# Attention kernel: two pairs' probabilities added up ahead of the denominators, and the value sums of one key block issued behind the fourth score

## The chip, the cores and the metric

The kernel runs on one core of a Trainium2 chip. The metric is the device time of one execution in microseconds (us); lower is better. Engines are named as in the profile: PE is TensorE, DVE is VectorE, ACT is ScalarE, POOL is GpSimd, SP is the engine whose queue issues the DMAs.

## What is computed

A layer-normed causal attention with 16 heads of 32 dimensions on an input of 4 x 2048 x 512, followed by a gated feed-forward layer. The attention, cut to what matters here:

```python
q, k, v = x @ Wq, x @ Wk, x @ Wv           # 4 batches, 16 heads of 32
scores = q k^T * tril                      # a masked score is 0, not minus infinity
attn = softmax(scores / T ** 0.5)          # so later keys weigh exp(0 - max) each
out = (attn @ v) @ Wo
```

For every query the kernel needs a row maximum, the exponentials of its allowed scores, their product with v (the value sums), and their plain sum (the denominator).

## The kernel before

The program has three stages. `project` makes q, k and v (to about 616 us), `attend` is the attention (616 to about 2780 us), `conclude` is the rest. Only `attend` changes.

**Steps, pairs and groups.** Heads are worked on four at a time (HG = 4, 128 partitions), and queries in chunks of 512 (CH). A step is one chunk c = 0 to 3 of one group of heads of one batch; 4 chunks x 4 groups of heads x 4 batches make 64 steps. A step needs the key blocks (128 keys) up to its own chunk. They go in pairs: a step has 2(c + 1) pairs, each with two key blocks ("half" 0 and 1). Four steps make 20 pairs, and 16 such groups of 20 make 320 pairs. I write (c, j) for pair j of a step of chunk c: (0,0), (0,1), (1,0) to (1,3), (2,0) to (2,5), (3,0) to (3,7), then (0,0) again. The last two pairs of a step lie on the diagonal: their blocks are 512, 384, 256 and 128 queries wide, all other blocks 512.

**What one pair costs each engine.** PE, in the order written in `_(pe)`: eight scores (`take_scores`, L921, one for each half and head, into three PSUM banks in turn), each with a "tile" ahead of it (`max_tile`, L940: raw scores of a later step, for its row maxima), then `tops` of the pair before for both halves (L976, value sums, 8 products on 32 columns of the array), then `bottoms` of the pair before that (L988, denominators: a column of ones against the summed probabilities, 16 products of 128 queries). ACT takes the exponentials of the scores into `probs` (L868). DVE takes the maximum of each tile (`take_max`, L764 masked and L767 whole), reads the sums (L803, L806), and once in a step `weigh_later`, `read_top` and `invert`. POOL zeroes the diagonal blocks (`select`, L705, one for each half of a diagonal pair) and adds half 1 of `probs` onto half 0 (`add_pair`, L714, two instructions of two heads each, once `tops` has read both), so that `bottoms` runs once for a pair. Once in a step it multiplies the value sums with the inverse denominators (`divide`, L728) and splits the result (`att_low`, L732).

**What sets the order.** Each engine runs its own list in program order and waits on semaphores. The tiles, sums and the few other users of the side banks (`ps_side`, SIDES = 4 banks in turn) are laid out by `side_plan`: `plan[p][q]` holds what PE issues around score q of pair p; spot 2HG comes after the scores, spot 2HG + 1 after the value sums. PE may issue a side product only when the one four before it has been read, mostly by DVE. POOL's list for loop p is: `att_low` and `divide` of steps that ended 7 and 6 pairs ago, `select` of pair p, `add_pair(p - 1)`, `count_later`. So `add_pair` of one pair stands ahead of `select` of the next pair but one.

Of the kernel before, what the change touches and what calls it, by code (L numbers as in the profile page):

```python
# [337 lines left out]
EVENS, ODDS = 3, 3  # L338
# [24 lines left out]
def side_plan(starts):  # L363
# [42 lines left out]
    for p in range(pairs):  # L406
# [16 lines left out]
    plan.append([[use("sum", steps - 1, p)] for p in (pairs - 2, pairs - 1)])  # L423
# [4 lines left out]
def attend(nc, qk_scr, v_scr, v_after, att_scr):  # L428
# [51 lines left out]
    with ctx:  # L480
# [9 lines left out]
        packed_weight = sb("packed_weight", [P, CH // DH])  # L490
        packed_later = sb("packed_later", [P, CH // DH])
# [6 lines left out]
        att_out = sb("att_out", [P, 2, 2, CH], F32R)  # L498
# [20 lines left out]
        tops_done, pair_summed = sem("tops_done"), sem("pair_summed")  # L519
        side_ready, side_read, weight0_ready = sem("side_ready"), sem("side_read"), sem("weight0_ready")  # L520
        neg_max_ready, nm_hi_ready, nm_stored = sem("neg_max_ready"), sem("nm_hi_ready"), sem("nm_stored")
        weight_packed, packed_later_ready = sem("weight_packed"), sem("packed_later_ready")
# [4 lines left out]
        att_stored = [sem(f"att_stored{p}") for p in range(2)]  # L527
# [4 lines left out]
        def _(sp):  # L532
# [35 lines left out]
            def pack_weight(s):  # L568

                sp.wait_ge(weight0_ready, s + 1)  # L570
                if s:
                    sp.wait_ge(packed_later_ready, s)
                for h in range(HG):
                    sp.dma_start(packed_weight[h * DH:(h + 1) * DH, :], weight0[h * DH:h * DH + 1, s % 2])\
                        .then_inc(weight_packed, 16)

            def pack(s):

                sp.wait_ge(bottom_read, starts[s + 1])
# [19 lines left out]
            def store(s):  # L599
# [4 lines left out]
                sp.dma_start(dst.rearrange("w p t -> p w t"), att_out[:, s % 2].bitcast(F32)).then_inc(att_stored[s % 2], 16)  # L604
# [11 lines left out]
            for p in range(PAIRS):  # L616
# [15 lines left out]
                for s in ended(p, 8):  # L632
                    store(s)
                for s in ended(p, 5):
                    spread_inverse(s)
                for s in ended(p, 4):
                    store_inverse(s)
                for s in ended(p, 3):
                    pack(s)
            for s in range(STEPS_):  # L640
                if last_pair(s) + 3 >= PAIRS:
                    pack(s)
                if last_pair(s) + 4 >= PAIRS:
                    store_inverse(s)
                if last_pair(s) + 5 >= PAIRS:
                    spread_inverse(s)
                if last_pair(s) + 8 >= PAIRS:
                    store(s)
            for s in att_stored:
                sp.wait_ge(s, 16 * STEPS_ // 2)  # L650

        @block.gpsimd
        def _(pool):
# [62 lines left out]

            def count_later(s):

                pool.wait_ge(weight_packed, 16 * HG * (s + 1))
                if s:  # L720
                    pool.wait_ge(packed_sum_ready, s)
                pool.tensor_tensor(packed_later[:, :], packed_weight[:, :], count[:, s % TC], ALU.mult)\
# [7 lines left out]
            def att_low(s):  # L730
                pool.wait_ge(att_hi_ready, s + 1)
                pool.tensor_tensor(att_out[:, s % 2, 1], quotient[:, :], att_out[:, s % 2, 0].bitcast(F32), ALU.subtract)\  # L732
                    .then_inc(att_lo_ready, 1)

            for p in range(PAIRS + 1):
                for s in ended(p, 7):
                    att_low(s)
                for s in ended(p, 6):
# [5 lines left out]
                if p:  # L744
                    add_pair(p - 1)
                for s in begun(p, 2):
                    count_later(s)
            for s in range(STEPS_):
                if starts[s] + 2 > PAIRS:
                    count_later(s)  # L750
                if last_pair(s) + 6 > PAIRS:
                    divide(s)
                if last_pair(s) + 7 > PAIRS:
# [3 lines left out]
        def _(dve):  # L757
# [37 lines left out]

            def add_sums(u):
# [3 lines left out]
                if p == starts[s]:  # L800
# [27 lines left out]
            def invert(s):  # L828
                dve.wait_ge(packed_loaded, 16 * HG * (s + 1))
                dve.wait_ge(packed_later_ready, s + 1)  # L830
                nc.vector.tensor_tensor(packed_sum[:, :], packed[:, :], packed_later[:, :], ALU.add).then_inc(packed_sum_ready, 1)
# [758 lines left out]
```

## Time and profile before

| | us |
|---|---|
| median of 3 runs | 3313.14 (3312.77 to 3314.31) |
| the profiled execution, its own time | 3319.45 |
| its span, first to last instruction | 3317.7 |
| PE busy | 3147.6 |
| DVE busy | 2278.5 |
| POOL busy | 1971.2 |
| ACT busy | 1489.6 |

Busy is the time in which at least one instruction of the engine ran, over the whole span. The three stages have different limits, so the shares of the span say little about `attend`; for that the rows further down take one group of 20 pairs by itself.

### The profile page before, as it was taken

The page shows a single profiled execution, that of the slowest core. Times are in us where ns is not written, and L with a number is a line of the kernel's source. Part 1 is how long each engine was busy: PE and PEld are TensorE (multiplying, and loading weights), DVE is VectorE, ACT ScalarE, POOL GpSimd, SP SyncE. Part 2 cuts the span into 40 slices and gives each one's busy share as a digit, 9 for nine tenths or more (in the row PEclk, how much of TensorE's full clock was granted, in tenths as well). Part 3 has the DMA queues.
Part 4 walks back from the last instruction along what each step waited for, and adds up shares of the span by engine and source line. Part 5 has one row for each costly group of instructions (what it writes and reads, how often), then busy time and mean ns, then how long its engine had stood idle before and what let it go on. Part 6 is the DMA issues. An engine that isn't in the chain of part 4 may idle for free. (4 is left out here: it accounts for less than half of the span.)

```text
span 3317.7 us, 67360 instructions
## 1 busy us (share of the span) xinstructions
PE 3147.6 (95%) x24876; PEld 2144.0 (65%) x24876; DVE 2278.5 (69%) x5629; ACT 1489.6 (45%) x3153; POOL 1971.2 (59%) x1527
## 2 busy tenths in 40 slices
PE   7999999899999999999999999999999994699997
PEld 6888888556666666666665666666666651188886
DVE  5344342787777787777777777778777741278888
ACT  2222222355555565555565555555555551011111
POOL 0000000567777776777777767776777673079999
PEclk9999999799999999999999999999999997899999
DMA  5455454623333242233332422333314114154542
GB/s 183 173 188 182 174 195 160 134 61 98 83 79 88 59 109 73 70 97 80 82 89 56 111 72 70 99 79 83 87 54 104 40 34 146 65 195 167 186 156 92
DMA packets 254357, 360.99 MB, mean 109 GB/s; under 512 B 54452, under 2 KB 91316, under 8 KB 253544
## 3 DMA queue, kind: packets, MB, share of 16 engines
q1 hardware_dynamic: 254056, 357.00, 36.5%
q8 instruction: 186, 3.05, 0.4%
q14 instruction: 115, 0.94, 0.1%
HBM read 219.00 MB, written 134.75 MB: 107 GB/s over the span
## 5 line engine op out<-in xcount | busy, mean ns | idle before, releaser
L868 ACT ACTIVATE probs<-ps_scores 128x512 f32<-128x512 f32 (+3 forms) x2560 | 1182.4, 543 | 894.6 <-PE ps_scores L921 846.2
L714 POOL TENSOR_TENSOR probs<-probs 128x1024 f32<-128x1024 f32 (+2 forms) x640 | 1231.4, 1945 | 345.6 <-PE ps_top L976 345.6
L940 PE MATMUL ps_side<-k_stack,q_stack 96*128 96x512 f32 (+3 forms) x2560 | 978.3, 396 | 41.4 <-DVE nm_lo L779 15.7
L767 DVE TENSOR_REDUCE maxima<-ps_side 128x1 f32<-128x512 f32 x1536 | 991.6, 683 | 20.7 <-PE ps_side L940 10.1
L921 PE MATMUL ps_scores<-q_stack,k_stack 98*128 98x512 f32 (+3 forms) x2560 | 944.2, 386 | 8.5 <-ACT probs L868 7.2
L940 PEld LDWEIGHTS ps_side<-k_stack,q_stack 96*128 96x128 f32 x2560 | 489.9, 192 | 265.3 <-DVE maxima L767 102.2
L921 PEld LDWEIGHTS ps_scores<-q_stack,k_stack 98*128 98x128 f32 x2560 | 480.4, 189 | 161.5 <-ACT probs L868 71.1
L976 PE MATMUL ps_top<-probs,v_in 128*32 128x512 f32 (+3 forms) x5120 | 538.1, 538 | 0.0
L764 DVE CUSTOM_DVE_ANT_0 ps_side<-ps_side,mask_qk 128x128 f32<-128x128 f32 (+3 forms) x1024 | 496.8, 495 | 24.1 <-PE ps_side L940 15.0
L988 PEld LDWEIGHTS ps_side<-probs,one_of 128*32 128x32 f32 x9216 | 261.7, 111 | 161.9 <-issue 125.2
L988 PE MATMUL ps_side<-probs,one_of 128*32 128x128 f32 x9216 | 314.5, 275 | 8.8 <-POOL probs L714 8.8
L806 DVE TENSOR_TENSOR bottom<-ps_side,bottom 128x128 f32<-128x128 f32 x256 | 74.7, 292 | 334.5 <-PE ps_side L988 334.5
L152 POOL TENSOR_TENSOR var_eps<-moments,eps 128x4 f32<-128x4 f32 x16 | 3.2, 201 | 498.2 <-DVE moments L179 498.2
L976 PEld LDWEIGHTS ps_top<-probs,v_in 128*32 128x32 f32 x5120 | 134.4, 109 | 245.4 <-issue 129.3
L306 PE MATMUL ps_mm<-xT_hi,w_hi 128*128 128x512 f32 x512 | 202.9, 396 | 5.0 <-DVE w_lo L212 5.0
L306 PE MATMUL ps_mm<-xT_hi,w_lo 128*128 128x512 f32 x512 | 200.2, 391 | 0.0
L306 PE MATMUL ps_mm<-xT_lo,w_hi 128*128 128x512 f32 x512 | 199.9, 390 | 0.0
L262 ACT ACTIVATE qk_out<-ps_mm 128x512 fp32r<-128x512 f32 x128 | 76.6, 599 | 271.8 <-PE ps_mm L306 271.8
L174 DVE BATCH_NORM_STATS2 stats<-x_in 128x6 f32<-128x512 f32 x64 | 39.6, 681 | 230.2 <-DMA x_in<-in_L_attn_x 230.2
L705 POOL TENSOR_SCALAR_AFFINE_SELECT probs<-probs 128x512 f32<-128x512 f32 x256 | 159.7, 640 | 43.9 <-ACT probs L868 42.7
L1519 PE MATMUL ps_y<-wg_hi,attT 128*128 128x512 f32 x512 | 169.4, 392 | 3.6 <-PEq L1053 2.6
L200 DVE TENSOR_TENSOR qk_out<-ps_mm,qk_out 128x512 fp32r<-128x512 f32 x128 | 85.7, 687 | 90.8 <-ACT qk_out L262 89.0
(163 smaller groups left out, 3670.8 us busy)
## 6 DMA issues: line engine op xcount, KB each, us to landing
qk_scr<-qk_out SPq DMA_DIRECT2D x128, 512.0 KB, 2.8
q_stack<-qk_scr SPq DMA_DIRECT2D x192, 256.0 KB, 5.9
k_stack<-qk_scr SPq DMA_DIRECT2D x192, 256.0 KB, 4.6
x_in<-in_L_attn_x SPq DMA_DIRECT2D x32, 1024.0 KB, 10.1
att_scr<-att_out SPq DMA_DIRECT2D x64, 512.0 KB, 3.0
attT<-att_scr SPq DMA_DIRECT2D x32, 1024.0 KB, 8.0
v_scr<-v_out SPq DMA_DIRECT2D x64, 256.0 KB, 2.0
v_in<-v_scr SPq DMA_DIRECT2D x16, 1024.0 KB, 5.7
```

Of the source, the lines that this page charges most:

```text
L200: nc.vector.tensor_tensor(qk_out[:, k, 1], ps_mm[:, k % BANKS], qk_out[:, k, 0].bitcast(F32), ALU.subtract).then_inc(qk_lo_ready, 1)
L306: last = nc.tensor.matmul(ps_mm[:, k % BANKS], lhsT, rhs, start=(c == 0 and t == 0), stop=(c == KC - 1 and t == 2))
L705: pool.affine_select(out=block, in_=block, compare_op=ALU.is_ge, fill=0.0, base=0, pattern=[[0, HG], [1, P]], channel_multiplier=-1).then_ ...
L714: pool.tensor_tensor(probs[:, one, hs, w0:CH], probs[:, one, hs, w0:CH], probs[:, other, hs, w0:CH], ALU.add).then_inc(pair_summed, 1)
L764: nc.vector.tensor_tensor_reduce(scores, scores, mask_qk[:, CH - width:CH], 1.0, FAR, ALU.add, ALU.max, to).then_inc(side_read, 1)
L767: nc.vector.tensor_reduce(to, scores, AX.X, ALU.max).then_inc(side_read, 1)
L868: nc.scalar.activation(probs[:, probs_buffer(p, half), h, w0:CH], ps_scores[:, n % BANKS, w0:CH], ACT.Exp, scale=SCALE).then_inc(probs_rea ...
L921: nc.tensor.matmul(ps_scores[:, n % BANKS, w0:CH], k_stack[0:STACK, par, h, j * P:(j + 1) * P], q_stack[0:STACK, c, h, w0:CH], start=True, ...
L940: nc.tensor.matmul(ps_side[:, u.bank, 0:width], q_stack[0:QK_ROWS, c, h, tb * P:(tb + 1) * P], k_stack[0:QK_ROWS, par, h, sc * CH:sc * CH ...
L976: last = nc.tensor.matmul(ps_top[rows, w0:CH], v_in[:, par, j, rows], probs[:, probs_buffer(p, half), h, w0:CH], start=(j == 0), stop=(p = ...
L988: last = nc.tensor.matmul(ps_side[h * DH:(h + 1) * DH, u.bank, 0:P], one_of[:, tb], probs[:, probs_buffer(p, 0), h, tb * P:(tb + 1) * P], ...
L1519: last = nc.tensor.matmul(ps_y[:, m % 2], attT[:, n % 2, a, c, (m % RT) * P:(m % RT + 1) * P], w[:, 0, c], start=(c == 0 and t == 0), stop ...
```

## The change

What it does, part by part:

- `add_two`: the sums of two neighbouring pairs of a step are added up, heads 0 and 1 by POOL, heads 2 and 3 by DVE. `bottoms` then runs once for two pairs, at the end of every even pair, four pairs behind (it was once for every pair, two behind).
- `probs` has 5 + 3 buffers in place of 3 + 3. To make room, `att_out` has one buffer in place of two.
- On PE each score stands ahead of its side product (it stood behind it), and `tops(p - 1, 0)` stands behind score 3 and its side product. Only `tops(p - 1, 1)` is left at the end of the pair.
- `pack`, `store_inverse`, `spread_inverse`, `invert`, `divide`, `att_high`, `att_low` and `store` of a step come one pair later. `packed_weight` and `packed_later` have two buffers, so `count_later` no longer waits for `invert` of the step before.

The diff, cut to its core (the first `add_two` is POOL's, the second DVE's):

```diff
-EVENS, ODDS = 3, 3
+EVENS, ODDS = 5, 3
...
-        if p >= 2:
-            spots[2 * HG + 1].append(use("sum", max(s for s in range(steps) if starts[s] <= p - 2), p - 2))
+        if p >= 4 and p % 2 == 0:
+            spots[2 * HG + 1].append(use("sum", max(s for s in range(steps) if starts[s] <= p - 4), p // 2 - 2))
...
+            def add_two(p):
+
+                w0 = slot(p, 0)[4]
+                one, other = probs_buffer(p - 1, 0), probs_buffer(p, 0)
+                pool.wait_ge(pair_summed, 2 * p + 1)
+                pool.tensor_tensor(probs[:, one, 0:2, w0:CH], probs[:, one, 0:2, w0:CH], probs[:, other, 0:2, w0:CH],
+                                   ALU.add).then_inc(two_summed[0], 1)
...
             for p in range(PAIRS + 1):
+                for s in ended(p, 8):
+                    att_low(s)
                 for s in ended(p, 7):
-                    att_low(s)
-                for s in ended(p, 6):
                     divide(s)
                 if p < PAIRS:
                     for half in range(2):
...
                 if p:
                     add_pair(p - 1)
+                if p and p % 2 == 0:
+                    add_two(p - 1)
...
+            def add_two(p):
+
+                w0 = slot(p, 0)[4]
+                one, other = probs_buffer(p - 1, 0), probs_buffer(p, 0)
+                dve.wait_ge(pair_summed, 2 * p + 2)
+                nc.vector.tensor_tensor(probs[:, one, 2:4, w0:CH], probs[:, one, 2:4, w0:CH], probs[:, other, 2:4, w0:CH],
+                                        ALU.add).then_inc(two_summed[1], 1)
...
             for p in range(PAIRS):
                 for s in ended(p, 2):
                     read_top(s)
+                if p >= 4 and p % 2 == 0:
+                    add_two(p - 3)
...
                 if h == 0 and half == 0 and p >= EVENS:
-                    act.wait_ge(side_ready, SUMS[p - EVENS].number + 1)
+                    if p % 2:
+                        act.wait_ge(side_ready, SUMS[(p - EVENS) // 2].number + 1)
+                    else:
+                        for part in two_summed:
+                            act.wait_ge(part, (p - EVENS) // 2 + 1)
...
             for p in range(PAIRS):
                 for q in range(2 * HG):
+                    take_scores(p, q // HG, q % HG)
                     for u in plan[p][q]:
                         use_side(u)
-                    take_scores(p, q // HG, q % HG)
+                    if q == HG - 1 and p >= 1:
+                        tops(p - 1, 0)
                 for u in plan[p][2 * HG]:
                     use_side(u)
                 if p >= 1:
-                    tops(p - 1, 0)
                     tops(p - 1, 1)
                 for u in plan[p][2 * HG + 1]:
                     bottoms(u)
```

Three places in the order of instructions. The first is PE's list from the start of pair (2,5) to the value sums in the middle of (3,0) (L921 or L945 scores, L940 or L964 tiles, L976 or L1000 value sums, L988 or L1013 denominators, L952 or L976 the product that spreads the first maxima). Before:

```order
L921 MATMUL ps_scores<-q_stack,k_stack 128x128
L952 MATMUL ps_side<-nm_rows,pick 128x512
L976 MATMUL ps_top<-probs,v_in 32x512 x4
L976 MATMUL ps_top<-probs,v_in 32x384 x4
L988 MATMUL ps_side<-probs,one_of 32x128 x16
L940 MATMUL ps_side<-k_stack,q_stack 128x512
L921 MATMUL ps_scores<-q_stack,k_stack 128x512
```

The same place now, the end of an odd diagonal pair and the start of the pair behind it:

```order
L964 MATMUL ps_side<-k_stack,q_stack 128x384
L976 MATMUL ps_side<-nm_rows,pick 128x512
L1000 MATMUL ps_top<-probs,v_in 32x384 x4
L945 MATMUL ps_scores<-q_stack,k_stack 128x512
L964 MATMUL ps_side<-k_stack,q_stack 128x512
```

The 16 denominator products are gone from the odd pair, and half of the value sums stands earlier, behind the fourth score.

The second place is POOL's list at the end of a step of chunk 3, the last two pairs of it on the diagonal (L714 or L713 `add_pair`, L705 or L704 `select`, L728 or L735 `divide`, L732 or L739 `att_low`, L721 now `add_two`). Before:

```order
L728 TENSOR_TENSOR quotient<-top,quotient 128x512
L714 TENSOR_TENSOR probs<-probs 128x1024 x2
L732 TENSOR_TENSOR att_out<-quotient,att_out 128x512
L705 AFFINE_SELECT probs<-probs 128x4x128 x2
L714 TENSOR_TENSOR probs<-probs 128x1024 x2
L705 AFFINE_SELECT probs<-probs 128x4x128 x2
L714 TENSOR_TENSOR probs<-probs 128x2x384 x2
```

Now:

```order
L735 TENSOR_TENSOR quotient<-top,quotient 128x512
L704 AFFINE_SELECT probs<-probs 128x4x128 x2
L713 TENSOR_TENSOR probs<-probs 128x1024 x2
L721 TENSOR_TENSOR probs<-probs 128x1024
L739 TENSOR_TENSOR att_out<-quotient,att_out 128x512
L704 AFFINE_SELECT probs<-probs 128x4x128 x2
L713 TENSOR_TENSOR probs<-probs 128x2x384 x2
```

Between the `select` of the first diagonal pair and that of the second there stood two adds; now there stand three adds and an `att_low`.

The third place is DVE's list at the start of an even pair, (3,2) (L801 `weigh_later` of the pair before, L810 now `add_two`, L776 and L773 maxima). Now:

```order
L801 SCALAR_TENSOR_TENSOR later_v<-ps_side,v_after,weight 128x128 x3
L810 TENSOR_TENSOR probs<-probs 128x2x256
L776 TENSOR_REDUCE maxima<-ps_side 128x1
L773 ISA ps_side,maxima<-ps_side,mask_qk 128x512
L773 ISA maxima 128x1
```

Ahead of the maxima of every even pair there is an add that reads `probs` twice; all maxima of the pair are queued behind it.

## Rows read from the trace of the kernel before

**Rows 1.** The page: busy time by engine, and the granted clock in 40 slices

```profile
PE 3147.6 (95%) x24876; PEld 2144.0 (65%) x24876; DVE 2278.5 (69%) x5629; ACT 1489.6 (45%) x3153; POOL 1971.2 (59%) x1527
...
PEclk9999999799999999999999999999999997899999
```

**Rows 2.** Windows of the ninth group: us, then busy (count) of PE, PEld, DVE, ACT, POOL

```profile
1693.10:1704.03 10.93, 10.86 (x117) 7.68 (x116) 8.41 (x23) 6.39 (x17) 7.76 (x9) 1.00 0.99 216
...
sum 132.88, PE 130.41 PEld 82.69 DVE 103.58 ACT 77.78 POOL 97.05; mean PE 32.60 PEld 20.67 DVE 25.90 ACT 19.44 POOL 24.26
```

**Rows 3.** Waits from 420 to 2650 us: total us, times, longest

```profile
POOL probs L714 <- PE ps_top L976: 325.8, 154, 8.6
...
PEld ps_side L940 <- DVE maxima L767: 101.0, 316, 0.5
```

**Rows 4.** PE in pair (3,2), in order of time: start, us

```profile
1784.95 0.40 PE L921 MATMUL ps_scores<-q_stack,k_stack 98*128 98x512 f32 x1
1785.18 0.40 PE L940 MATMUL ps_side<-k_stack,q_stack 96*128 96x512 f32 x1
...
1788.70 1.92 PE L976 MATMUL ps_top<-probs,v_in 128*32 128x512 f32 x16
1790.44 1.06 PE L988 MATMUL ps_side<-probs,one_of 128*32 128x128 f32 x32
```

**Rows 5.** PE in pairs (2,5) and (3,0), in order of time

```profile
1765.34 0.39 PE L921 MATMUL ps_scores<-q_stack,k_stack 98*128 98x256 f32 x1
...
1770.74 0.40 PE L921 MATMUL ps_scores<-q_stack,k_stack 98*128 98x512 f32 x1
...
1772.67 0.40 PE L921 MATMUL ps_scores<-q_stack,k_stack 98*128 98x512 f32 x1
...
1774.98 0.86 PE L976 MATMUL ps_top<-probs,v_in 128*32 128x256 f32 x16
```

**Rows 6.** POOL in the same stretch, in order of time

```profile
1764.66 4.70 POOL L714 TENSOR_TENSOR probs<-probs 128x1024 f32<-128x1024 f32 x2 [0.74 <-PE ps_top L976]
1769.32 1.28 POOL L728 TENSOR_TENSOR quotient<-top,quotient 128x512 f32<-128x512 f32 x1
1770.55 1.22 POOL L705 TENSOR_SCALAR_AFFINE_SELECT probs<-probs 128x512 f32<-128x512 f32 x2
...
1784.36 2.38 POOL L714 TENSOR_TENSOR probs<-probs 128x1024 f32<-128x1024 f32 x1 [6.36 <-PE ps_top L976]
```

**Rows 7.** POOL's groups by shape: busy us, mean ns of one, idle before

```profile
L714 POOL TENSOR_TENSOR probs<-probs 128x1024 f32<-128x1024 f32 x384 | 907.4, 2384 | 265.5 <-PE ps_top L976 265.5
...
L705 POOL TENSOR_SCALAR_AFFINE_SELECT probs<-probs 128x512 f32<-128x512 f32 x256 | 159.7, 640 | 43.9 <-ACT probs L868 42.7
...
L728 POOL TENSOR_TENSOR quotient<-top,quotient 128x512 f32<-128x512 f32 x64 | 81.8, 1278 | 56.9 <-DMA quotient<-inv_scr 56.8 <-issue 0.2
```

**Rows 8.** DVE's groups by shape

```profile
L806 DVE TENSOR_TENSOR bottom<-ps_side,bottom 128x128 f32<-128x128 f32 x256 | 74.7, 292 | 334.5 <-PE ps_side L988 334.5
...
L212 DVE TENSOR_TENSOR w_lo<-w_raw,w_hi 128x2048 fp32r<-128x2048 f32 x3 | 6.7, 2288 | 0.6 <-ACT w_hi L252 0.6
```

**Rows 9.** DVE in pair (3,3): two maxima of 512 columns back to back

```profile
1796.30 1.28 DVE L767 TENSOR_REDUCE maxima<-ps_side 128x1 f32<-128x512 f32 x2
```

**Rows 10.** POOL and DVE in the last stage, in order of time

```profile
3106.82 1.29 POOL L1388 TENSOR_TENSOR gated<-gate,bc_in 128x512 f32<-128x512 f32 x1
...
3107.70 0.95 DVE L1419 TENSOR_TENSOR gated<-gated,x 128x512 f32<-128x512 f32 x1
...
3108.06 1.74 POOL L1380 TENSOR_TENSOR x_beta<-x,beta 128x512 f32<-128x512 f32 x1
```

**Rows 11.** The DVE instruction of rows 10 over all 64: min/median/max ns

```profile
L1419 DVE TENSOR_TENSOR gated<-gated,x x64: 679/1178/1682, 2929.0 to 3307.4; 128x512 f32<-128x512 f32 x64
```

**Rows 12.** PE at the end of attend, in the time line

```profile
2764.07 2.79 PE L988 MATMUL ps_side<-probs,one_of 128*32 128x128 f32 x48 [2.98 <-POOL probs L714]
```

**Rows 13.** The window behind that wait: columns as in rows 2, then clock

```profile
2764.00:2767.30 3.30, 2.79 (x48) 2.37 (x48) 0.68 (x3) 0.00 (x0) 1.29 (x2) 0.50 0.00 0
```

More of the change, by code:

```diff
@@ L419, in side_plan @@
         spots[2 * HG] += [use("spread", s) for s in first] + [use("behind", s) for s in second]
-        if p >= 2:
-            spots[2 * HG + 1].append(use("sum", max(s for s in range(steps) if starts[s] <= p - 2), p - 2))
+        if p >= 4 and p % 2 == 0:
+            spots[2 * HG + 1].append(use("sum", max(s for s in range(steps) if starts[s] <= p - 4), p // 2 - 2))
         plan.append(spots)
-    plan.append([[use("sum", steps - 1, p)] for p in (pairs - 2, pairs - 1)])
+    plan.append([[use("sum", steps - 1, pairs // 2 - n)] for n in (2, 1)])
     assert turned == steps
@@ L518, in attend @@
         scores_ready, probs_ready, probs_selected = sem("scores_ready"), sem("probs_ready"), sem("probs_selected")
[L519 removed]
+        tops_done, pair_summed, two_summed = sem("tops_done"), sem("pair_summed"), [sem(f"two_summed{n}") for n in range(2)]
         side_ready, side_read, weight0_ready = sem("side_ready"), sem("side_read"), sem("weight0_ready")
         neg_max_ready, nm_hi_ready, nm_stored = sem("neg_max_ready"), sem("nm_hi_ready"), sem("nm_stored")
[L522 removed]
+        weight_packed, packed_later_ready = [sem(f"weight_packed{p}") for p in range(2)], sem("packed_later_ready")
         top_read, bottom_read, packed_loaded = sem("top_read"), sem("bottom_read"), sem("packed_loaded")
@@ L526, in attend @@
         att_ready, att_hi_ready, att_lo_ready = sem("att_ready"), sem("att_hi_ready"), sem("att_lo_ready")
-        att_stored = [sem(f"att_stored{p}") for p in range(2)]
+        att_stored = sem("att_stored")
         block = ctx.enter_context(nc.Block())
@@ L799, in add_sums @@
                 dve.wait_ge(side_ready, u.number + 1)
-                if p == starts[s]:
+                if 2 * p == starts[s]:
                     if s >= 2:
@@ L846, in _ @@
                     if q == 2 * HG:
-                        for s in ended(p, 4):
+                        for s in ended(p, 5):
                             invert(s)
-            for spot in plan[PAIRS]:
+            for p, spot in zip((PAIRS - 3, PAIRS - 1), plan[PAIRS]):
+                add_two(p)
                 for u in spot:
@@ L902, in _ @@
                     if q == 3:
-                        for s in ended(p, 7):
+                        for s in ended(p, 8):
                             att_high(s)
@@ L980, in bottoms @@
             def bottoms(u):
-                p = u.tile
+                p = 2 * u.tile
                 w0 = slot(p, 0)[4]
                 wait_bank(u)
-                pe.wait_ge(pair_summed, 2 * p + 2)
+                for part in two_summed:
+                    pe.wait_ge(part, u.tile + 1)
                 for tb in range(w0 // P, RT):
```

65 lines of the change are left out of this document (32 added, 33 removed).

## The prediction

> **What bounds the kernel now.** I read the page first. PE is busy for 95% of the span at full clock [rows 1], which says that PE time is what counts, but not how much of it is work. The only stage that changes is `attend`, 16 groups of 20 pairs. Windows over one group show 132.9 us, with PE busy 130.4, DVE 103.6 and POOL 97.1 [rows 2]. The busy time of PE hides short waits, since its matmuls are pipelined and overlap. So I price PE's work by the distance from one start to the next. A score or tile of 512 columns takes 0.235 us (1784.95 to 1785.18), narrower ones in proportion; the value sums of a full pair 1.74 (1788.70 to 1790.44) and its 16 denominator products 1.06 [rows 4]. In a group that is 32 us of scores, 32 of tiles, 17 x 1.74 = 30 of value sums (34 key blocks' worth of 512 queries), 18 x 1.06 = 19 of denominators (16 full pairs and four half ones) and some 4.5 of the small products of a step: 117.5 us. The other 15.4 us are waits of a few tenths, mostly for side banks that DVE has yet to read: two maxima of 512 columns take DVE 1.28, so about 0.6 each [rows 9], while PE makes a score and a tile in 0.47. The wait list shows that as many short waits [rows 3]. POOL is far from its limit: it waits for the value sums often [rows 3].
>
> **The change, part by part, for one group of 132.9 us.**
>
> *Denominators on PE.* 18 full sets of 16 products become 10 (six full couples of pairs and four diagonal ones). That takes off 8 x 1.06 = 8.5 us, all of it PE time. PE's own work is then 109.0 us.
>
> *Value sums behind the fourth score.* No instruction is added. DVE gets 0.87 us to catch up in the middle of the pair, where it was idle at the end. This can recover between nothing and the 15.4 us. The odd diagonal pairs lie behind narrow exponentials and gain too. I take a little under half, 7 us, since pairs with `weigh_later` and `read_top` fill DVE almost wholly.
>
> *POOL's adds.* An instruction of 1024 elements per partition takes 907.4/384 = 2.36 us; the four diagonal adds have 512 elements, for which the nearest row is `divide` with 1.28 [rows 7]. That is 6 x 2.36 + 4 x 1.28 = 19.3 us, so POOL has 116.4 us of work in a group.
>
> *DVE's adds.* No row of `attend` has them. The nearest is an add of two SBUF operands of 2048 elements, 2.29 us, and one of 512 takes 0.68 when undisturbed [rows 8, 11]: 1.2 for 1024 elements, 0.7 for 512. Six and four of them are 10 us, less ten reads of sums at 0.29 [rows 8]: DVE has 110.7 us.
>
> *The port between the two.* In the last stage a DVE add of the same kind starts while POOL is in an add that ends at 3108.06 + 0.05. It takes 0.95 instead of 0.68, and POOL's next add, which starts back to back, takes 1.74 instead of 1.29 [rows 10]; over 64 such adds DVE's duration runs from 0.68 to 1.68 [rows 11]. So each waits for the other's current instruction, and DVE gets its turn at POOL's next boundary. The Trainium skill ("SBUF — State Buffer", Who interferes with whom) says that a DVE instruction with two SBUF inputs contends with a POOL instruction that reads SBUF and that the later one blocks until the first ends; the trace agrees. By that rule the two halves of the add do not run side by side. Were they free of each other, the 6 us below would be about 1 and the 11.8 about 8.5 (three times 1.1 less), and the sum -6 a group, 3219 us in place of 3352. In the sum: each DVE add holds POOL up by about its own length, 1.1 or 0.5, so POOL's 116.4 becomes up to 125. And DVE waits up to 2.36 before it starts.
>
> *What DVE's wait costs PE.* DVE issues its add at the start of an even pair. POOL begins `add_pair` when the last value sums of the pair before are done: at that moment or a little earlier. So at the starts of (1,0), (1,2), (2,2), (3,2) and (3,6) DVE finds the port taken, waits 1.5 to 2.3 and then adds for 0.6 to 1.1: about 3 us in which it reads no tile. The four side banks and the value sums cover 2.9 us (four scores, four tiles, 0.87 of value sums), and the first read takes another 0.6. From there the pair runs at DVE's rate. I get 0.7 to 2.0 per place, 6 us together. At the other even starts POOL is at a boundary, or the wait is inside the stall below.
>
> *The late `select`.* This is the largest term. `tops` of the second diagonal pair needs its `select`. Today in (2,5) and (3,0): POOL starts the full `add_pair` at 1764.66, then 4.7 of it, `divide`, and both selects end by 1771.8; PE wants them at 1774.98 [rows 5, 6]. After the change, from the same 1764.66: 4.7 of `add_pair`, 2.36 of `add_two`, 1.1 held up by DVE's half (which waits for that very `add_pair` and so finds POOL's `add_two` begun), 0.6 of `select`: 1773.4. PE now wants half 0 behind the fourth score: pair (2,5) takes 5.40 - 1.06 = 4.3 and the four scores with tiles 1.93, so it is there at 1771.6 [rows 5]. That is a stall of 1.9 even with POOL on time. It holds at the end of chunks 1, 2 and 3; not of chunk 0, where the adds ahead are short. I followed POOL's list through a group with these durations. At the end of chunk 1 it is on time: 1.9. At the end of chunk 2 it comes 1.8 late out of (2,3) and has both selects of (2,4) still ahead: 4.6. At the end of chunk 3 `att_low` (1.28) stands in the list too and POOL is 0.8 late: 4.0. Two small waits at the first diagonal pair behind them make 1.3. Together 11.8 us.
>
> *Costed at nothing.* `count_later` no longer waits for `invert`: POOL waited there while its next add was not due either. The shift of `divide` and the rest by a pair: inverse and store land within a pair of 6 us, and the sums have buffers. The fetch of `probs` buffers by ACT: `two_summed` is three pairs old when asked for. If that cover is gone, each costs what POOL is late, up to 2 us a step.
>
> **The sum.** -8.5 - 7 + 6 + 11.8 = +2.3 us per group, 16 groups: +37. The end of `attend` has one more add before the last denominators, +2. The profiled execution took 3319.45 with a span of 3317.7, 0.2% over the median of 3313.14; the difference is taken on the median: **3352 us**, 1.2% slower.
>
> **Rivals.**
>
> *POOL's work alone is the limit (faster).* If DVE keeps up and the waits of PE vanish nearly wholly, a group takes POOL's 125 us plus some 4 in which POOL must wait at (1,0) and (1,1). That is 129, 3.9 less than now, so 62 less in all: 3250. For it: POOL and PE are close in work, 125 against 109, and a stall of PE gives the late engines time. Against it: POOL waits for PE in a few places now by as much as 6.36 [rows 6], and that can't be filled ahead.
>
> *The stated saving comes through (faster).* Only PE's products and half of its waits count, and no select is late: 16 x (8.5 + 2) = 168 less, 3145. Against it is the chain of 1764.66: it would need DVE's half to be free and POOL's third add to be hidden. With POOL at 125 this can't go under 125 x 16, which is 3190 in all.
>
> *The clock falls in the stalls (slower by more).* PE waited 2.98 us at the end of `attend` for POOL's adds, and the next 3.3 us were granted 0.50, that is 1.2 GHz [rows 12, 13]. Two stalls of over 4 us a group could do that 32 times, at up to 1.7 us each: 54 more, 3406. Against it: POOL has 3 us in hand behind two of the three stalls.
>
> *Gains and stalls cancel.* 3307 to 3320, if a DVE add slips in ahead of POOL's at half of the places (6 becomes 3.5).
>
> **How the numbers follow.** My forecast has 0.46, POOL's limit 0.31, the saving in full 0.05, the clock 0.10, and no change 0.08. A measurement of this kernel can tell about 0.2%. The range leaves out the full saving and the far end of the clock: 3235 to 3410. Mine alone would be 3325 to 3385, from the bound on the waits recovered (7 +- 2) and on the selects. Slower 0.56, same 0.08, faster 0.36.
>
> **What would show it.** In the changed profile PE should wait for POOL's `select` at the value sums, some three times a group by 2 to 5 us: a few hundred us that stand nowhere now, about 190 in all. POOL's adds should have a mean over 2.4, with a group of them near 3.4. DVE's `add_two` of 1024 elements should take 2 to 3.5 in the mean, not 1.2. POOL's waits for value sums should fall from 326 to under 200. I am wrong if the waits at `select` are under 1 us: then POOL got there earlier than I followed. I am wrong the other way if DVE's adds come between POOL's without waiting.

## The result: 3752.6 us, 13% slower

The changed kernel takes 3752.56 us (median of 4 runs, 3735.38 to 3754.5), the kernel before 3313.61 (4 runs, 3312.77 to 3314.31): ratio 1.1313, 95% interval 1.128 to 1.1347. The forecast was 3352 with a range up to 3410. The direction was right, the size was not: 439 us in place of 39.

### The profile after

The page, busy time by engine and the granted clock in 40 slices, against [rows 1]:

```profile
PE 3289.4 (88%) x20780; PEld 2086.6 (56%) x20780; DVE 2888.8 (77%) x5629; ACT 1535.0 (41%) x3153; POOL 2361.4 (63%) x1687
...
PEclk9999997999998999899899999999899897689999
```

PE has 4096 instructions less and is busy for longer. DVE gained 610 us of busy time with the same number of instructions, where I had costed 160 additions less 160 reads at some 110. The first place to look is therefore DVE.

The ninth group in a window, against [rows 2] (us, then busy and count of PE, PEld, DVE, ACT, POOL, then clock):

```profile
1910.29:2070.28 159.99, 140.47 (x1004) 79.33 (x1001) 140.19 (x281) 80.84 (x172) 122.68 (x79) 0.93 0.28 68
```

160.0 us in place of 132.9, and 160.7 in the mean over the groups. POOL's 122.7 lies within my bound of 125. DVE's 140.2 does not fit its 110.7.

DVE and POOL by shape (busy us, mean ns of one, idle before), against [rows 7, 8]:

```profile
L713 POOL TENSOR_TENSOR probs<-probs 128x1024 f32<-128x1024 f32 x384 | 955.0, 2507 | 356.8 <-PE ps_top L1000 356.6
...
L810 DVE TENSOR_TENSOR probs<-probs 128x1024 f32<-128x1024 f32 x96 | 445.0, 4635 | 8.5 <-POOL probs L713 8.5
...
L721 POOL TENSOR_TENSOR probs<-probs 128x1024 f32<-128x1024 f32 x96 | 229.0, 2386 | 0.0
...
L810 DVE TENSOR_TENSOR probs<-probs 128x512 f32<-128x512 f32 x64 | 153.3, 2396 | 1.8 <-POOL probs L713 1.8
...
L848 DVE TENSOR_TENSOR packed_sum<-packed,packed_later 128x16 f32<-128x16 f32 x64 | 99.7, 1558 | 3.2 <-DMA packed<-bottom 3.2
```

DVE's additions of 1024 elements have a mean of 4.64 us; I had 1.1 of work and up to 2.4 of wait. The same view of before has this row for the small sum:

```profile
L831 DVE TENSOR_TENSOR packed_sum<-packed,packed_later 128x16 f32<-128x16 f32 x64 | 19.4, 303 | 10.3 <-DMA packed<-bottom 9.5
```

`packed_sum`, an operation of 16 elements that the change does not touch but that also reads two SBUF operands, went from 0.30 to 1.56 us. I had not costed it. All 160 additions of DVE in one row, minimum, median and maximum in ns:

```profile
L810 DVE TENSOR_TENSOR probs<-probs x160: 679/2686/17317, 647.7 to 3197.5; 128x1024 f32<-128x1024 f32 x96, 128x512 f32<-128x512 f32 x64
```

The longest takes 17.3 us. 30 of the 160 take over 3.6 us, more than one POOL addition and their own work, and these 30 hold 257 of the 598 us. The waits from 628 to 3170 us (total, times, longest), against [rows 3]:

```profile
POOL probs L713 <- PE ps_top L1000: 475.8, 188, 9.3
...
PE ps_side L964 <- DVE maxima L776: 99.7, 72, 5.9
...
PE ps_side L970 <- DVE maxima L773: 82.6, 30, 5.1
...
PE ps_top L1000 <- POOL probs L704: 39.1, 30, 2.1
```

PE's longest waits in these rows are for DVE's maxima, up to 5.9 us. The wait for `select`, my largest term with some 190 us, is 39. POOL waits more for the value sums than before, 476 us, and not under 200.

One of these places in order of time, pair (2,4) of the ninth group. POOL:

```profile
1988.03 0.22 POOL L729 TENSOR_TENSOR packed_later<-packed_weight,count 128x16 f32<-128x16 f32 x1
1988.21 1.29 POOL L739 TENSOR_TENSOR att_out<-quotient,att_out 128x512 fp32r<-128x512 f32 x1
1989.46 4.66 POOL L713 TENSOR_TENSOR probs<-probs 128x1024 f32<-128x1024 f32 x2
1994.07 0.64 POOL L704 TENSOR_SCALAR_AFFINE_SELECT probs<-probs 128x512 f32<-128x512 f32 x1
1999.26 0.64 POOL L704 TENSOR_SCALAR_AFFINE_SELECT probs<-probs 128x512 f32<-128x512 f32 x1 [4.55 <-ACT probs L892]
```

DVE:

```profile
1988.57 7.21 DVE L810 TENSOR_TENSOR probs<-probs 128x1024 f32<-128x1024 f32 x1
1995.71 0.28 DVE L773 CUSTOM_DVE_ANT_0 ps_side<-ps_side,mask_qk 128x128 f32<-128x128 f32 x1
```

PE:

```profile
1986.90 1.06 PE L1000 MATMUL ps_top<-probs,v_in 128*32 128x512 f32 x8
...
1996.11 0.48 PE L970 MATMUL ps_side<-ident,neg_max 128*128 128x128 f32 x1 [4.84 <-DVE maxima L773]
...
1999.13 1.88 PE L1000 MATMUL ps_top<-probs,v_in 128*32 128x512 f32 x8
```

DVE's addition begins at 1988.57, while POOL is in `att_low`. By the prediction it would get its turn at 1989.5. It does not, nor at the boundary between the two adds near 1991.8, nor at 1994.1. POOL's `select` ends at 1994.71, POOL goes idle, and 1.07 us later DVE is done: 6.1 us of waiting. No tile is read meanwhile, and PE stands for 4.84 us. Then PE runs slowly, as the windows show (the column ahead of the last two is the clock):

```profile
1987.90:1991.30 3.40, 3.37 (x21) 1.55 (x17) 3.37 (x4) 2.07 (x4) 3.40 (x4) 1.00 0.00 0
1991.30:1996.10 4.80, 0.00 (x0) 0.00 (x0) 4.80 (x4) 0.49 (x1) 3.41 (x3) 0.78 0.00 0
1996.10:2001.80 5.70, 5.69 (x49) 3.52 (x49) 4.20 (x19) 1.74 (x4) 1.30 (x2) 0.59 0.10 37
```

The granted clock was 1.00 before the stall and 0.59 over the 5.7 us after it, most of them at 1.2 GHz. The eight products of one half block, 1.06 us at 1986.90, took 1.88 at 1999.13. Over `attend` the clock is 0.91 (628 to 3170 us); before it was 0.99. So the stall is paid twice, and a slow PE holds back POOL's next addition as well.

The Trainium skill ("SBUF — State Buffer", Who interferes with whom) says of the shared pair of ports that whoever comes later is blocked for the whole of the other's instruction. The trace agrees for one instruction, `att_low` up to 1989.50, and goes beyond it here: DVE was passed over at three boundaries at which a POOL instruction ended. The measurement decides.

### The profile page after: what moved, and what is told of

It is laid out like the page before. It is cut to its first block and busy times, and to the rows that moved or that the text cites. A ratio compares the mean times of both kernels' runs of the same rounds, so it can differ in the third digit from the quotient of the medians.

```text
span 3752.7 us, 59004 instructions
## 1 busy us (share of the span) xinstructions
PE 3289.4 (88%) x20780; PEld 2086.6 (56%) x20780; DVE 2888.8 (77%) x5629; ACT 1535.0 (41%) x3153; POOL 2361.4 (63%) x1687
## 5 line engine op out<-in xcount | busy, mean ns | idle before, releaser
L892 ACT ACTIVATE probs<-ps_scores 128x512 f32<-128x512 f32 (+3 forms) x2560 | 1211.6, 535 | 1194.6 <-PE ps_scores L945 1182.4
L713 POOL TENSOR_TENSOR probs<-probs 128x1024 f32<-128x1024 f32 (+2 forms) x640 | 1284.6, 2028 | 476.6 <-PE ps_top L1000 476.3
L964 PE MATMUL ps_side<-k_stack,q_stack 96*128 96x512 f32 (+3 forms) x2560 | 1007.0, 410 | 191.6 <-DVE maxima L776 99.7
L776 DVE TENSOR_REDUCE maxima<-ps_side 128x1 f32<-128x512 f32 x1536 | 995.5, 680 | 82.3 <-PE ps_side L964 80.1
L945 PE MATMUL ps_scores<-q_stack,k_stack 98*128 98x512 f32 (+3 forms) x2560 | 1018.3, 417 | 11.6 <-ACT probs L892 9.2
L945 PEld LDWEIGHTS ps_scores<-q_stack,k_stack 98*128 98x128 f32 x2560 | 499.8, 200 | 522.2 <-ACT probs L892 292.4
L964 PEld LDWEIGHTS ps_side<-k_stack,q_stack 96*128 96x128 f32 x2560 | 521.8, 204 | 383.4 <-DVE maxima L776 186.4
L1000 PE MATMUL ps_top<-probs,v_in 128*32 128x512 f32 (+3 forms) x5120 | 644.2, 578 | 39.5 <-POOL probs L704 39.1
L810 DVE TENSOR_TENSOR probs<-probs 128x1024 f32<-128x1024 f32 (+1 forms) x160 | 598.3, 3739 | 10.3 <-POOL probs L713 10.3
L773 DVE CUSTOM_DVE_ANT_0 ps_side<-ps_side,mask_qk 128x128 f32<-128x128 f32 (+3 forms) x1024 | 493.8, 492 | 70.4 <-PE ps_side L964 67.8
L721 POOL TENSOR_TENSOR probs<-probs 128x1024 f32<-128x1024 f32 (+1 forms) x160 | 310.9, 1943 | 0.0
L704 POOL TENSOR_SCALAR_AFFINE_SELECT probs<-probs 128x512 f32<-128x512 f32 x256 | 172.1, 686 | 142.9 <-ACT probs L892 142.8
L1013 PEld LDWEIGHTS ps_side<-probs,one_of 128*32 128x32 f32 x5120 | 178.3, 130 | 110.6 <-issue 72.0
L1013 PE MATMUL ps_side<-probs,one_of 128*32 128x128 f32 x5120 | 206.7, 313 | 26.5 <-DVE probs L810 26.5
L1000 PEld LDWEIGHTS ps_top<-probs,v_in 128*32 128x32 f32 x5120 | 105.2, 111 | 219.1 <-ACT probs L892 126.4
```

Of the source, the lines that this page charges most:

```text
L713: pool.tensor_tensor(probs[:, one, hs, w0:CH], probs[:, one, hs, w0:CH], probs[:, other, hs, w0:CH], ALU.add).then_inc(pair_summed, 1)
L721: pool.tensor_tensor(probs[:, one, 0:2, w0:CH], probs[:, one, 0:2, w0:CH], probs[:, other, 0:2, w0:CH], ALU.add).then_inc(two_summed[0], 1)
L773: nc.vector.tensor_tensor_reduce(scores, scores, mask_qk[:, CH - width:CH], 1.0, FAR, ALU.add, ALU.max, to).then_inc(side_read, 1)
L776: nc.vector.tensor_reduce(to, scores, AX.X, ALU.max).then_inc(side_read, 1)
L810: nc.vector.tensor_tensor(probs[:, one, 2:4, w0:CH], probs[:, one, 2:4, w0:CH], probs[:, other, 2:4, w0:CH], ALU.add).then_inc(two_summed[ ...
L892: nc.scalar.activation(probs[:, probs_buffer(p, half), h, w0:CH], ps_scores[:, n % BANKS, w0:CH], ACT.Exp, scale=SCALE).then_inc(probs_rea ...
```

## The experiments

All ratios are to the kernel before on the same chip. "A group" is the time of 20 pairs, from the first score of a group to that of the next, as a mean over the 15 groups that have a next one; "a pair" is measured likewise, from its first score to that of the next pair.

### The order of PE alone, and the additions with one operand

`order_only` is the kernel before with nothing but PE's new order:

```diff
                 for q in range(2 * HG):
+                    take_scores(p, q // HG, q % HG)
                     for u in plan[p][q]:
                         use_side(u)
-                    take_scores(p, q // HG, q % HG)
+                    if q == HG - 1 and p >= 1:
+                        tops(p - 1, 0)
...
-                    tops(p - 1, 0)
                     tops(p - 1, 1)
```

> The kernel before with one part of the change: each score ahead of its side product and the first half of the value sums behind the fourth score; denominators, adds and buffers as before. If the port is to blame for the loss, this part is harmless and gives back some of PE's short waits: 3200 to 3290 us. If the new place of the value sums costs (they ask POOL's select earlier), it is slower than 3313, up to 3400.

Measured: 3309.83 us (10 runs), ratio 0.9982 (0.9972 to 0.9991). Both ranges that I gave were missed. A group takes 133.8 in place of 134.1 us in the mean, and even that comes mostly from the first group (143.2 in place of 146.8); the median group takes 133.0 in place of 132.9. So of the 7 us a group that I expected from recovered waits, none came in a group of the middle. With 0.2% under the kernel before, it is the fastest kernel of this study that computes everything.

`one_operand` takes away what, if the port is the cause, makes DVE's addition wait: its second SBUF operand. It has a maximum of the same 1024 or 512 elements in its place, and so leaves heads 2 and 3 of every second pair out of the denominators:

```diff
-                nc.vector.tensor_tensor(probs[:, one, 2:4, w0:CH], probs[:, one, 2:4, w0:CH], probs[:, other, 2:4, w0:CH],
-                                        ALU.add).then_inc(two_summed[1], 1)
+                nc.vector.tensor_reduce(two_max[:, 0:2], probs[:, one, 2:4, w0:CH], AX.X, ALU.max).then_inc(two_summed[1], 1)
```

> The changed kernel with DVE's add of two heads replaced by a maximum over the same elements of one buffer, so DVE reads one operand from SBUF and not two (heads 2 and 3 of the second pair are left out of the denominators). DVE's instruction then is as long (1.2 us) but should not need the port. Port theory: its duration is 1.2 us always, the stalls of PE go and the time falls to 3150 to 3320. Theory that POOL's extra add and the late select are the cost: POOL's work is as before, so it stays above 3600.

Measured: 3541.9 us, ratio 1.0694 (1.0663 to 1.0724): 211 us back, but 227 over before remain, and the time lies between the two ranges. DVE by shape shows what still waits:

```profile
L848 DVE TENSOR_TENSOR packed_sum<-packed,packed_later 128x16 f32<-128x16 f32 x64 | 287.0, 4485 | 8.3 <-DMA packed<-bottom 7.9
...
L811 DVE TENSOR_REDUCE two_max<-probs 128x2 f32<-128x1024 f32 x96 | 116.5, 1213 | 22.1 <-POOL probs L714 22.1
```

The stand-in takes 1.21 us, as I had sized the addition by its work. The sum of 16 elements, still with two SBUF operands, now takes 4.5 us in the mean. The wait had moved, and so this run alone did not show what the port costs.

### All second additions on POOL

`all_pool` is the whole kernel with all four heads of `add_two` on POOL (two instructions) and none on DVE.

> The changed kernel with all four heads of the second add on POOL and none on DVE. POOL has 19 us more work in a group of 20 pairs, 136 us in all. Port theory: no long DVE wait any more, the time is POOL's, 16 x 136 to 16 x 145 in attend, that is 3360 to 3500, and so faster than the changed kernel in spite of more work on POOL. POOL-work theory: slower than the changed kernel, 3850 or more.

Measured: 3847.53 us, ratio 1.1611 (1.159 to 1.1632). It is slower than the change, with no DVE addition in `attend` at all, and so the 3360 to 3500 of the port theory was wrong and the other theory's 3850 nearly met. But `packed_sum` still reads two operands. `packed_sum` in this kernel, minimum, median and maximum:

```profile
L851 DVE TENSOR_TENSOR packed_sum<-packed,packed_later x64: 165/5600/23770, 669.1 to 3297.1; 128x16 f32<-128x16 f32 x64
```

The same 16 elements take from 0.165 to 23.8 us, beside a POOL that has more work.

### No second SBUF operand on DVE in attend

`no_port` is `one_operand` with `packed_sum` likewise down to one operand; `all_pool_no_port` does that to `all_pool`. Both leave the later keys' share out of the denominators as well.

```diff
-                nc.vector.tensor_tensor(packed_sum[:, :], packed[:, :], packed_later[:, s % 2], ALU.add).then_inc(packed_sum_ready, 1)
+                nc.vector.tensor_reduce(packed_sum[:, :], packed[:, :].rearrange("p (n o) -> p n o", o=1), AX.X, ALU.max)\
+                    .then_inc(packed_sum_ready, 1)
```

> The one-operand kernel in which packed_sum too reads one operand on DVE (the share of the later keys is left out of the denominators as well). Now no DVE instruction in attend reads SBUF twice. In the one-operand kernel packed_sum, 16 elements wide, took 287 us in all and up to 15. If those waits are what is left of the loss, the time falls from 3542 to 3330 to 3400, and the pairs (2,1), (2,5) and (0,0) lose their 4 to 6 us. If the rest is POOL's list and the late select, it stays above 3480.

> All four heads of the second add on POOL, and packed_sum with one operand (the later keys' share left out of the denominators). No DVE instruction of attend reads SBUF twice, so what this loses against the kernel before is POOL's work of 136 us in a group and the selects behind it. Port theory: 3420 to 3520, far under the 3848 of the same kernel with packed_sum's two operands. If POOL's work was the cost there: 3750 or more.

Measured: `no_port` 3340.22 us, ratio 1.0077 (1.006 to 1.0094); `all_pool_no_port` 3587.85, ratio 1.082 (1.0802 to 1.0838). The two stand-ins in `no_port`, minimum, median and maximum in ns:

```profile
L811 DVE TENSOR_REDUCE two_max<-probs x160: 662/1209/1222, 646.4 to 2782.0; 128x2 f32<-128x1024 f32 x96, 128x2 f32<-128x512 f32 x64
...
L848 DVE TENSOR_REDUCE packed_sum<-packed x64: 146/156/172, 667.0 to 2789.4; 128x16 f32<-128x16 f32 x64
```

Neither is ever held up. The maximum writes two elements where the addition wrote up to 1024, but the stand-in of `packed_sum` writes the same 16: there the second operand is all that went, and with it every wait. Of the 439 us of the change, 412 go with the port, among them what the lower clock and the late engines cost behind each wait. Of the three pairs that I had named, (2,1) and (2,5) became 6.0 and 6.7 us shorter than in `one_operand`, and (0,0) did not (10.57 after 9.69): there PE waits for `select`, as the next experiment shows.

`all_pool_no_port` lies between its two ranges: `packed_sum` cost 260 us there, and 272 over before remain. On POOL alone the additions are dear without any port: the waits of PE there (total, times, longest) show why.

```profile
PE ps_top L1001 <- POOL probs L704: 246.7, 80, 6.9
```

Here it is `select` that comes late, the mechanism I had predicted for the change.

### The late `select`

`no_port_select` is `no_port` with POOL's second addition behind the `select` of the next pair, where it stood ahead of it:

```diff
+                if p >= 2 and p % 2:
+                    add_two(p - 2)
                 if p:
                     add_pair(p - 1)
-                if p and p % 2 == 0:
+                if p == PAIRS:
                     add_two(p - 1)
```

> The no-port kernel with POOL's second add put behind the selects of the next pair in place of ahead of them. The late select was the largest term of my sum, 11.8 us in a group of 20 pairs: if it is right, this kernel is 100 to 190 us faster than no_port and under 3313. If the select is not what PE waits for, the two differ by under 30 us.

Measured: 3310.62 us (10 runs), ratio 0.9984 (0.9975 to 0.9994), 30 us under `no_port`. In `no_port` PE waits for `select` for this long in `attend`:

```profile
PE ps_top L1001 <- POOL probs L705: 73.0, 48, 6.5
```

So the mechanism is there, at 48 places. At the ends of chunks 1, 2 and 3 the wait is 0.4, 1.2 and 2.7 us, where I had 1.9, 4.6 and 4.0. Behind it PE is granted a lower clock, 0.72 in pair (0,0) in the mean and 0.89 in (3,0), and so these two pairs are 4.9 and 2.6 us longer than in `order_only`: 7.5 us a group. The move makes (0,0), (3,0) and (2,0) 6.3 us shorter together, 100 us in all, but only 30 come through.

The rest goes to (0,1), which takes 9.69 us in place of 5.48. The moved addition now stands in POOL's list ahead of the `select` of the next step's first pair, as here in the ninth group. POOL, and PE at the value sums of that pair:

```profile
1688.02 2.38 POOL L722 TENSOR_TENSOR probs<-probs 128x1024 f32<-128x1024 f32 x1
1690.36 3.58 POOL L714 TENSOR_TENSOR probs<-probs 128x768 f32<-128x768 f32 x2
1693.90 1.22 POOL L705 TENSOR_SCALAR_AFFINE_SELECT probs<-probs 128x512 f32<-128x512 f32 x2
```

```profile
1694.68 1.93 PE L1003 MATMUL ps_top<-probs,v_in 128*32 128x512 f32 x8 [1.87 <-POOL probs L705]
```

PE waits 1.87 us for it, and over the pair the clock is 0.66:

```profile
1691.51:1701.55 10.04, 8.11 (x41) 4.77 (x37) 3.67 (x10) 2.73 (x9) 7.44 (x9) 0.66 0.70 181
```

This comes in every group but the first. The late `select` was moved, not removed: the 30 us are the difference of two places, which the total alone (forecast: 100 us or more if PE waits for `select`, under 30 if not) does not tell.

This kernel is also the fastest here with the saving on PE, and it only equals `order_only` (3309.83). Pair by pair against `order_only`: the six odd pairs (1,3), (2,3), (2,5), (3,3), (3,5) and (3,7) lose 0.86 to 0.91 us each ((2,3) 7.13 to 6.26) and two more 0.38, some 6 us a group. I had taken 8 x 1.06 = 8.5. Then (0,1) takes 9.69 in place of 5.80 and (0,0), (3,0) and (2,1) 2.1 more together: 6.0 us. The saving is made and given back, most of it at that `select`.

### Gaps between POOL's instructions

If DVE is passed over because POOL goes from one instruction straight to the next, a moment of rest should let it in. In `gaps`, the whole kernel, POOL waits after each of its instructions in the loop for the completion of that instruction; the diff shows one of six such places. `gaps_select` adds the move of `add_two`.

```diff
                     pool.tensor_tensor(probs[:, one, hs, w0:CH], probs[:, one, hs, w0:CH], probs[:, other, hs, w0:CH],
                                        ALU.add).then_inc(pair_summed, 1)
+                    pool.wait_ge(pair_summed, 2 * p + half + 1)
```

> The changed kernel in which POOL, behind every instruction, waits until that instruction is done, which leaves a short gap between two of them. If DVE's waits of 7 to 10 us come from POOL's instructions following each other without a gap, then DVE gets the port at the next gap: no add of DVE over 3.6 us, and 3400 to 3550 us. If DVE waits for another reason, its longest waits stay and the time is 3750 or more, since POOL is slower by the gaps.

> A whole kernel (nothing left out): the gaps kernel, 3622, with POOL's second add behind the selects of the next pair. If the select is what is left of the stalls there, 3430 to 3530. If it is the work of POOL and DVE with their turns at the port, 3580 to 3640.

Measured: `gaps` 3621.81 us, ratio 1.0912 (1.0887 to 1.0937); `gaps_select` 3529.0, ratio 1.0644 (1.0621 to 1.0667). Added waits on POOL make the changed kernel 131 us faster. DVE's additions are down from 598.3 to 311.2 us, and none of them is longer than 3.46, as forecast for the case that POOL's missing gaps hold DVE off; the time missed its range (3400 to 3550). `gaps_select` lies within the range of its first theory.

What decides who is passed over? I sorted DVE's additions and `packed_sum` of ten traces that began while a POOL instruction ran and another stood right behind it, starting less than 50 ns after its end. When the running one was the first of a back-to-back run (246 cases) or the second (2), DVE came next each time; when it was the third to sixth, in 115 of 153; when it was the seventh or a later one, in 5 of 116. These cases are not independent: the 153 and the 116 are some twenty and fifteen places of the programs, each repeated in up to 16 groups. `gaps_every_second` tests that by hand: it is the whole kernel with POOL's waits only so often that no run is longer than two.

```diff
                     pool.tensor_tensor(probs[:, one, hs, w0:CH], probs[:, one, hs, w0:CH], probs[:, other, hs, w0:CH],
                                        ALU.add).then_inc(pair_summed, 1)
+                pool.wait_ge(pair_summed, 2 * p + 2)
```

> The whole changed kernel; POOL waits for the completion of its own instruction only behind each second add of a pair, behind its second addition, and behind the second select, so that no run of back-to-back instructions is longer than two. Theory 1 (DVE is passed over only while POOL is in the third or a later instruction of a run): DVE's longest addition stays under 4.7 us (rest of one POOL addition of 2.4 and its own), few or none over 3.6, and the time is 3600 to 3640, as with all gaps. Theory 2 (at any boundary of a run DVE may be passed over, some four times in ten): DVE's additions of up to 6.1 us, ten to twenty of them over 3.6, and 3640 to 3700.

Measured: 3615.24 us, ratio 1.0909 (1.089 to 1.0927), as with all gaps. DVE's additions in it:

```profile
L817 DVE TENSOR_TENSOR probs<-probs x160: 668/2210/3464, 648.3 to 3058.7; 128x1024 f32<-128x1024 f32 x96, 128x512 f32<-128x512 f32 x64
```

No run longer than two, no addition over 3.46 us: theory 1 held. It shows that runs of at most two cap DVE's wait in this kernel, and not that the place in the run is what decides, since the kernel has no longer run to compare. This is also why the row on which my rule rested did not show it: in the last stage [rows 10, 11] POOL was in the fourth instruction of a run at most when DVE came, so that stage could not show a long run.

### The old order of PE in the changed kernel

`two_only`, `gaps_old_order` and `no_port_old_order` have the order of before back; the edit is that of `order_only`, the other way round.

> The changed kernel with PE's order of before: each score behind its side product, both halves of the value sums at the end of the pair. Theory 1 (the order matters little, the port does nearly all): before to order_only gave 6 us, so 3740 to 3775, and DVE's adds keep a mean of 3.4 to 4.0 us with some thirty over 3.6. Theory 2 (the value sums behind the fourth score are what brings DVE's add and POOL's adds together, since POOL's pair addition may then start at another moment against DVE's): under 3650, with few adds over 3.6 us.

> The whole changed kernel with gaps between POOL's instructions, and PE's order of before. Theory 1 (order worth a few us either way, as alone): 3610 to 3640 against 3622 with the new order. Theory 2 (POOL, with longer instructions, is late at the second select, and the earlier need costs PE in full): under 3600.

> The kernel no_port (DVE's second addition and its small sum read one SBUF operand each; heads 2 and 3 of every second pair and the later keys' share are left out of the denominators) with PE's order of before. Theory 1 (the half block behind the fourth score only brings the need for the second select forward): 3310 to 3335, faster than no_port's 3340, since the stall at the value sums of the second diagonal pair shrinks. Theory 2 (the order helps DVE as in before, 6 us or more): 3345 to 3360.

Measured: `two_only` 3694.32 us, ratio 1.1141 (1.1122 to 1.1159); `gaps_old_order` 3530.08, ratio 1.0653 (1.0635 to 1.067); `no_port_old_order` 3334.12, ratio 1.0058 (1.0042 to 1.0075). The new order gains 6 us alone (0.9982), costs 58 with the additions, 92 with additions and gaps, and 6 without the port. So the two halves of the change work against each other. `no_port_old_order` lies within the range of its first theory. For `two_only` the second theory's mechanism holds, but its numbers do not (under 3650, few long additions; 22 are over 3.6 us), and the first theory's range is missed as well. The gaps' second theory (under 3600) held in time, and PE's wait for `select` did fall, from 134.8 to 31.2 us. That is not all of it: the pairs (1,0), (1,2), (2,2) and (3,2) became 5.7 us a group shorter too.

Those four pairs are 6.0 us a group shorter in `two_only` than in the changed kernel as well, against 0.6 between the same two orders without the port. So it is the port that makes the order dear there. The same addition of DVE at the start of (1,2), ninth group, and POOL's `add_pair` beside it, show how. In `two_only`, DVE and then POOL:

```profile
1914.48 0.67 DVE L810 TENSOR_TENSOR probs<-probs 128x512 f32<-128x512 f32 x1
```

```profile
1914.96 2.46 POOL L713 TENSOR_TENSOR probs<-probs 128x1024 f32<-128x1024 f32 x1 [5.41 <-PE ps_top L1000]
```

And in the changed kernel:

```profile
1940.54 2.56 DVE L810 TENSOR_TENSOR probs<-probs 128x512 f32<-128x512 f32 x1
```

```profile
1940.15 5.16 POOL L713 TENSOR_TENSOR probs<-probs 128x1024 f32<-128x1024 f32 x2 [5.30 <-PE ps_top L1000]
```

With both halves of the value sums (1.74 us) at the end of the pair, DVE has read the last tiles and issued its addition 0.48 us before POOL's begins, and it takes 0.67. With 0.87 us of value sums there it comes 0.39 late and takes 2.56. The starts of (2,2) and (3,2) are alike (0.56 and 0.68 ahead; 0.22 and 0.26 behind). Over the kernel the 64 additions of 512 elements take 44.3 us in `two_only` and 153.3 in the changed kernel. That it gains no more than 58 us has a reason in `packed_sum`, which now comes upon long runs of POOL: 229.0 us in place of 99.7. What part of the 58 us is the 39 us of PE's waits for `select`, which `two_only` does not have, I did not separate.

## Why the prediction was wrong

**"DVE gets its turn at POOL's next boundary", and the 6 us that rest on it: the step that failed.** The port costs 412 us, some 26 a group. The places I had named are not far off: against `no_port`, the pairs (1,0), (1,2), (2,2), (3,2) and (3,6) are 1.5, 1.9, 1.4, 0.9 and 3.5 us longer, 9.0 in place of 6. Where I wrote "at the other even starts POOL is at a boundary, or the wait is inside the stall" lies more: (2,4) takes 14.39 in place of 6.82, (2,0) 3.5 and (2,1) 3.2 us more, since there DVE comes into a long run of POOL and is passed over (in (2,4) in every group, in (2,0) in some). (2,1) is not even a pair with an addition; `packed_sum` waits in it. I had listed as instructions with two SBUF operands only those that the change adds, and so `packed_sum` stood in no term of the sum. In place of the 6 us, the runs show 26 a group.

**The late `select`, 11.8 a group: right in kind, wrong in size.** I worked with a PE that keeps its pace. In the changed kernel PE is held up before it gets there, and the wait is 39 us in all. With the port out of the way it is 73 us; with the lower clock behind it, it costs 7.5 us a group against `order_only`, and nothing at the end of chunk 1.

**Value sums behind the fourth score, -7: worth -0.3 alone in the mean group and nothing in the median one, and a cost in company.** The 15.4 us that I called waits were a remainder, not a row of the wait list. What they are stays open; the order that gives DVE time did not recover them. I asked what the gap in the middle gives DVE and not what the shorter end takes from it: 58 us in this kernel.

**Denominators, -8.5: about -6**, seen in the odd pairs of `no_port_select`, some 0.87 us for a full set of 16 products. The 1.06 was the duration of a row, where the other terms went by the distance from start to start.

**The direction was in part luck.** Without the port's 6 us my sum was -3.7 a group, faster than before. The runs without the port show +0.9 (`no_port` 135.0 us a group, before 134.1). The saving came to 6 and not 8.5, the recovery to next to nothing and not 7, the stall to 7.5 and not 11.8. What made the kernel 13% slower was the term that I had at 6.

**POOL's work: right.** 122.7 us in the ninth group against a bound of 125; its additions of 1024 elements have a mean of 2.51 against "over 2.4". **The DVE work of an addition: right**, 1.21 us in the stand-in. **The clock: the rival was named and cut short.** It fell behind stalls, to 0.59 over 5.7 us in the place shown; I had bounded it by two stalls a group. No run here has the port's waits without the slow clock, so its share of the 412 us stays open.

**The rival "POOL's work alone is the limit" fell** by the same step: it needs a DVE that keeps up. `no_port` does not bring it back: with nothing waiting for the port, a group takes 135.0 us and not 129, with `select` late. Still open is what exactly decides whether DVE is let in within a run of three to six.

## What to carry to other kernels

Before an instruction with two SBUF operands goes to DVE beside a busy POOL, look at how long POOL's back-to-back runs are and not only at its longest instruction; and list all instructions of DVE that read twice from SBUF, the smallest too. A turn-taking seen in one stage holds for runs as long as those in that stage. When two edits go in together, measure each alone: what ends a pair may be the cover under which another engine gets in first. And where an edit moves work in an engine's list, compare pair by pair: moving the addition behind `select` won 100 us at three places and lost some 70 at others, and the total shows only the 30 between them.

## What was not expected of the hardware

- An operation of 16 elements on DVE took up to 23.8 us with two SBUF operands beside POOL (`all_pool`); in the changed kernel it took at least 0.154.
- A DVE addition that takes 1.22 us undisturbed took up to 17.3 us; with no POOL run longer than two instructions, at most 3.46.
- Adding waits on POOL made the whole kernel faster, 3752.56 to 3621.81 us.
